# A third PSUM buffer for picked pairs, one bank for all turned blocks, and turns made by ordinary products

## The chip, the cores and the metric

The kernel runs on one core of a Trainium2 chip. The metric is the device time of one execution in microseconds (us). Before the change it is 944.92 us, the median of 3 runs that lie between 943.25 and 945.61 us. The engines are named as in the profile: PE is TensorE's matmul stream and PEld its weight loads, DVE is VectorE, ACT is ScalarE, POOL is GpSimd, and SP issues transfers.

## The reference, cut to what matters

Two graph convolutions with a maximum over neighbours, and then a feed-forward layer in which eight experts each choose 512 rows.

```python
def _graph_conv_max(x, src, dst, W_rel, b, W_root):
    agg = jax.ops.segment_max(x[src], dst, num_segments=N)    # N = 1250 nodes, 512 features
    agg = jnp.where(jnp.isfinite(agg), agg, 0.0)
    return agg @ W_rel.T + b + x @ W_root.T                   # both matrices 512 x 512
h = relu(_graph_conv_max(layernorm(x), ..., W1_rel, b1, W1_root))   # 41250 edges
h = relu(_graph_conv_max(h, ..., W2_rel, b2, W2_root))
x = x + h
probs = softmax(layernorm(x) @ Wr, axis=0)                    # over the nodes, 8 experts
vals, idx = top_k(probs.T, 512)
out_e = gelu(selected @ W1 + b1) @ W2 + b2                    # 512 -> 256 -> 512, for each expert
x = x + scatter_add(vals * out_e, idx)
```

## The kernel before, in words

After a preparation (edges per node, nodes ranked by degree, lists of neighbours), the nodes stand in ten blocks of 128 rows. Each of the two layers goes through the ten blocks, so block k runs from 0 to 19; the profile's lines for both layers are the same, as the code is written out twice by a Python loop.

The maximum over the neighbours of a block comes by two ways that meet at its end. **Picked pairs:** the table of all nodes stands in SBUF in ten chunks of 125 rows, each as three bf16 parts. For each chunk two neighbours of every row are picked by a product of a 0/1 selector with the chunk: `pairs` (L1156 to L1167) makes for pair j six products of 512 columns, three parts for each of two neighbours, into a buffer of two PSUM banks, and DVE takes the maximum of it with `acc` (`pe_pair`, L891). There are ten pairs to a block and two buffers, `pp0` and `pp1`, used in turn, so PE may start a pair only when DVE has taken the one before the last. **Gathered pairs:** the other neighbours are fetched by POOL's indirect transfers, two rows' lists at a time (L838), into a ring of six pairs of slots, and DVE takes their maximum into `accg` (`pool_pair`, L902). SP counts landings and passes them on (`ready`); DVE gives slots back (`done`).

The order of a block on each engine is written out by hand. On DVE (`vec_tile`): the first pair together with three gathered lists (`first_three`, L908, L920), pairs 1 to 5 with a small step of the block before in between (L925 in the first layer, L940 to L947 and a start of a reciprocal root in the second), a run of gathered pairs whose number depends on the block, then pairs 6 to 9 with two gathered pairs in between, and `merge` (L976 to L990), which writes `agg` and raises `fin`. On PE (`pe_tile`): pairs 0 and 1, the turn of the `agg` of the block before (`neighbours`), half its product with the weights (L1136), pair 2, the other half, pairs 3 and 4, the turn of the block's own rows (`root`), pair 5, the product of the own rows (`root_product`, L1122 and L1124), pairs 6 to 9, and in the second layer the turn of the normalized rows (`turn_rows`) and the router's product (`logits`, L1149).

A **turn** is the helper `four` (L1101 to L1105): four PE transposes of 128 by 128 in f32 that fill one PSUM bank, which ACT then copies to SBUF (L1208, L1213, L1263). Own rows and normalized rows go to `pt0`, the aggregate to `pt1`, both banks of `prow`; `pg`, its third bank, gathers the block's product. The bank `pl` holds the router's logits. After the layers the feed-forward part uses the same helper: for each of seven experts `turn` (L1546 on) turns four blocks of fetched rows by way of `pt0` and `pt1`, DVE copies them out (L1544), and `up` (L1563) and `down` (L1576) follow on PE.

The eight banks of PSUM are thus: two buffers of two banks each, three in `prow`, and `pl`.

Of the kernel before, what the change touches and what calls it, by code (L numbers as in the profile page):

```python
# [6 lines left out]
ALU, ACT, AX = mybir.AluOpType, mybir.ActivationFunctionType, mybir.AxisListType  # L7

P = 128
# [5 lines left out]
NQ = -(-N // P)  # L15
# [25 lines left out]
KP = 2  # L41
TC = NC * KP
PAIRS = TC // 2
# [32 lines left out]
def build(nc, x, src, dst, w1_rel, b1, w1_root, w2_rel, b2, w2_root, wr, fw1, fb1, fw2, fb2, out):  # L76
    with ExitStack() as ctx:
# [3 lines left out]
        def ps(name, shape, dt=F32):  # L81
            return ctx.enter_context(nc.psum_tensor(name, shape, dt))
# [23 lines left out]
        hot = weights[:, 4 * C * D:4 * C * D + NC * 3 * D // 2].bitcast(BF16).rearrange("p (c w d) -> p c w d", c=NC, w=3)  # L106
# [134 lines left out]
        pt0, pt1, pg = (prow[:, 512 * i:512 * i + 512] for i in range(3))  # L241
        pp = [ps("pp0", [P, 2, 512]), ps("pp1", [P, 2, 512])]
        ph, po = ([pp[i][:, u, :] for u in range(2)] for i in range(2))
        pl = ps("pl", [P, 512])

        names = """x dst small dnx gt gfree gedge gmax edge general w fw fw2 tab src dstf rec recs xs
# [508 lines left out]
        for l in range(2):  # L755
# [131 lines left out]
            def pe_pair(k, j):  # L887

                v.wait_ge(S["pairs"], k * PAIRS + (j + 1))
                v.wait_ge(S["pa"], k * PAIRS + j)  # L890
                v.tensor_tensor(acc[:, :, :], acc[:, :, :], pp[j % 2][:, :, :], ALU.max).then_inc(S["pa"], 1)  # L891

            def in_ring(slot):

                return ring.rearrange("p (h a) d -> p h a d", a=2)[:, bass.ds(slot % SUBS, 1), :, :]\
                    .rearrange("p h a d -> p (h a) d")
# [7 lines left out]
            def first_three(k, lo):  # L904

                v.wait_ge(S["ready"], first_pair + lo + (FLYING + 1))
                v.wait_ge(S["pairs"], k * PAIRS + 1)
                v.tensor_tensor(acc[:, :, :], in_ring(lo), pp[0][:, :, :], ALU.max).then_inc(S["pa"], 1)  # L908
                v.wait_ge(S["pa"], k * PAIRS + 1)
                v.sem_inc(S["apart_v"], 1)  # L910
                if k % NQ == HEAVY:
                    v.wait_ge(S["ready"], first_pair + lo + (FLYING + 2))
                    v.wait_ge(S["done"], first_pair + lo + SUBS)
                    v.scalar_tensor_tensor(accg, carry[:, :].unsqueeze(1).to_broadcast([P, 2, D]), cap[:, :],
                                           in_ring(lo + 1), ALU.min, ALU.max).then_inc(S["done"], 2)
                    pool_pair(lo + 2)
                else:
                    v.wait_ge(S["ready"], first_pair + lo + (FLYING + 3))
                    v.wait_ge(S["done"], first_pair + lo + SUBS)
                    v.tensor_tensor(accg, in_ring(lo + 1), in_ring(lo + 2), ALU.max).then_inc(S["done"], 3)  # L920
# [74 lines left out]
            def vec_tile(k):  # L995
                q = k % NQ
                both = v.value_load(both1[0:1, q:q + 1], min_val=MINP // 2 - 2, max_val=NQ * LCAP // 2 * 64)
                lo, m = both // 64, both % 64
                if k:
                    v.wait_ge(S["fin"], k)  # L1000
                    v.sem_inc(S["apart_v"], 1)
                if k == 0:
                    v.wait_ge(S["pairs"], 1)
                    v.tensor_copy(acc[:, :, :], pp[0][:, :, :]).then_inc(S["pa"], 1)
                    for j in range(1, PAIRS):
                        pe_pair(k, j)
                    v.wait_ge(S["ready"], first_pair + lo + (FLYING + 2))
                    v.wait_ge(S["done"], first_pair + lo + SUBS)
                    v.tensor_tensor(accg, in_ring(lo), in_ring(lo + 1), ALU.max).then_inc(S["done"], 2)
                    pool_pair(lo + 2)  # L1010
                    with v.Fori(3, m) as i:
                        pool_pair(lo + i)
                    pool_pair(lo + m)
                    pool_pair(lo + m + 1)
                elif k == NQ:
                    rest(0)
                    rest(1)
                    lowest(0)
                    rest(2)
                    lowest(1)  # L1020
                    rest(3)
                    lowest(2)
                    first_three(k, lo)
                    for j in range(1, PAIRS):
                        if j + 3 < NC:
                            rest(j + 3)
                        if j + 2 < NC:
                            lowest(j + 2)
                        pe_pair(k, j)
                        if j == 6:  # L1030
                            with v.Fori(3, m) as i:
                                pool_pair(lo + i)
                        if j == 7:
                            pool_pair(lo + m)
                        if j == 8:
                            pool_pair(lo + m + 1)
                else:
                    first_three(k, lo)
                    pe_pair(k, 1)
                    pe_pair(k, 2)  # L1040
                    if l:
                        add_and_moments(q - 1)
                        pe_pair(k, 3)
                        guess(q - 1)
                    else:
                        pe_pair(k, 3)
                    pe_pair(k, 4)
                    if l == 0 and q:
                        clamp(q - 1)
                    pe_pair(k, 5)  # L1050
                    with v.Fori(3, m) as i:
                        pool_pair(lo + i)
                    pe_pair(k, 6)
                    pe_pair(k, 7)
                    pool_pair(lo + m)
                    pe_pair(k, 8)
                    pool_pair(lo + m + 1)
                    pe_pair(k, 9)
                v.wait_ge(S["done"], first_pair + lo + m + (SUBS + 2))
                v.sem_inc(S["apart_v"], 1)  # L1060
                merge(k)
# [38 lines left out]

            def four(dst_bank, in_, event):  # L1101
                for c in range(C):
                    ins = t.transpose(dst_bank[:, c * P:c * P + P], in_[:, c * P:c * P + P], ident[:, :])  # L1103
                ins.then_inc(S[event], 1)

            def root(k):

                if k == 0:
                    t.wait_ge(S["xs"], 16 * NQ)
                if k:  # L1110
                    t.wait_ge(S["rTe"], k)
                if k >= NQ:
                    t.wait_ge(S["h"], k - NQ + 1)
                four(pt0, own_row[k % NQ], "rT")

            def root_product(k, cs):

# [8 lines left out]
            def neighbours(k):  # L1126

                t.wait_ge(S["fin"], k + 1)
                four(pt1, agg, "aT")

            def neighbours_product(k, cs=range(C)):

# [7 lines left out]
            def turn_rows(q):  # L1140

                t.wait_ge(S["xn"], q + 1)
                four(pt0, xin, "nT")

            def logits(q):

# [6 lines left out]
            def pairs(k, js):  # L1153

                u = k % 2
                for j in js:  # L1156
                    if j == 0:
                        t.wait_ge(s_hot[u], k // 2 * 2 + 2)
                    if j > 1 or k:
                        t.wait_ge(S["pa"], k * PAIRS + (j - 1))  # L1160
                    if k == NQ:
                        t.wait_ge(S["hl"], j + 1)
                    for i in range(KP):
                        for w in range(3):
                            ins = t.matmul(pp[j % 2][:, i, :], sel[u][:, j * KP + i, :], hot[:, j, w, :],  # L1165
                                           start=w == 0, stop=w == 2)
                    ins.then_inc(S["pairs"], 1)  # L1167

# [36 lines left out]
            def own_rows(k):  # L1205

                a.wait_ge(S["rT"], k + 1)
                a.activation(rootT[:, :, :].rearrange("p c m -> p (c m)"), pt0, ACT.Copy).then_inc(S["rTe"], 1)  # L1208

            def aggregate(k):  # L1210

                a.wait_ge(S["aT"], k + 1)
                a.activation(aggT[:, :, :].rearrange("p c m -> p (c m)"), pt1, ACT.Copy).then_inc(S["aTe"], 1)  # L1213

            def hidden_rows(q):

# [41 lines left out]
            def turned(q):  # L1258

                a.wait_ge(S["xn"], q + 1)  # L1260
                a.dma_start(xnd[q * P:q * P + P, :], xin[:, :]).then_inc(S["xns"], 16)
                a.wait_ge(S["nT"], q + 1)
                a.activation(own_row[q], pt0, ACT.Copy).then_inc(S["nTe"], 1)  # L1263
                a.wait_ge(S["lg"], q + 1)
                a.activation(LT[:, q * P:q * P + P], pl[:, 0:P], ACT.Copy).then_inc(S["lge"], 1)

# [405 lines left out]
```

## Time and profile before

| what | value |
|---|---|
| time, median of 3 runs | 944.92 us (943.25 to 945.61) |
| profiled execution, its own time | 944.64 us |
| its span, first to last instruction | 942.8 us |
| PE busy | 706.4 us (75%) |
| DVE busy | 680.4 us (72%) |
| POOL busy | 552.9 us (59%) |
| ACT busy | 269.9 us (29%) |
| mean granted clock of PE | 0.913 of 2.4 GHz |

The first layer's blocks lie at about 128 to 414 us of the span, the second's at about 438 to 740 us, the choice of rows up to about 818 us, and the experts after it. A busy share is a mean over these stages; in none of them is an engine's whole-run share the reason for the time. A PE row of an f32 product counts two records for each product, one of a transpose counts one.

### The profile page before, as it was taken

What the parts mean: (1) busy time and instruction counts of PE and PEld (TensorE: products, weight loads), DVE (VectorE), ACT (ScalarE), POOL (GpSimd) and SP (SyncE); (2) the same over time, 40 slices, a digit from 0 to 9 for tenths busy, and PEclk for the clock granted to TensorE, in tenths of its full rate; (3) what the DMA queues carried; (4) which work ended last, traced back from release to release, by engine and by line L of the source; (5) the groups of instructions that cost most, each with busy time, mean ns of one, the idle gap of its engine ahead of it and who ended that gap; (6) DMA issues with size and microseconds to landing.
All of it is one profiled execution on the core that took longest, in us unless ns stands there. A gap on an engine that the chain in (4) does not pass through costs nothing.

```text
span 942.8 us, 9702 instructions
## 1 busy us (share of the span) xinstructions
PE 706.4 (75%) x2541; PEld 321.9 (34%) x2541; DVE 680.4 (72%) x1232; ACT 269.9 (29%) x389; POOL 552.9 (59%) x537
## 2 busy tenths in 40 slices
PE   0219566887688898863697958887887698899996
PEld 0106222333233333321243423343443353354442
DVE  3679857888788878854988988888898697933120
ACT  0356260222022222202444224422442132022222
POOL 5654427767777776755656677667666000765644
PEclk9858877999799999977999979998999799899999
DMA  5816437767777676648556767677756300696746
GB/s 138 248 13 204 124 122 217 216 174 207 218 218 206 181 215 182 207 162 237 168 166 209 235 190 247 210 229 233 219 162 174 101 1 1 184 251 109 136 79 87
DMA packets 64771, 162.18 MB, mean 172 GB/s; under 512 B 16384, under 2 KB 20756, under 8 KB 64710
## 3 DMA queue, kind: packets, MB, share of 16 engines
q0 software_dynamic: 40448, 124.74, 48.2%
q1 hardware_dynamic: 17004, 17.16, 6.5%
q10 hardware_dynamic: 7272, 19.74, 6.2%
q8 instruction: 20, 0.33, 0.1%
q14 instruction: 27, 0.21, 0.1%
HBM read 143.37 MB, written 18.11 MB: 171 GB/s over the span
## 4 chain that ended last, share of the span: by engine, by line
PE 38%; DVE 30%; issue 14%; DMA 7%; ACT 5%; POOL 4%; DVEq 2%; POOLq 0%; ACTq 0%; SPq 0%
PE pp L1165 9%; DVE acc L891 7%; PE prow L1136 7%; DVE weights L902 6%; PE pp L1563 5%; DMA mem<-tab,ic 5%; PE pp L1576 5%; PE prow L1103 3%; PE prow L1124 3%; POOL mem L838 2%; DVE mem L1403 2%; PE pp L1346 1%; DVE acc L976 1%; DVE acc L978 1%; ACT aggT L1213 1%
## 5 line engine op out<-in xcount | busy, mean ns | idle before, releaser
L838 POOL DMA_INDIRECT mem<-tab,ic x372 | 395.5, 1063 | 193.8 <-issue 120.1
L1165 PE MATMUL pp<-weights,slots 128*128 128x512 bf16 x1200 | 305.1, 404 | 99.2 <-DVE acc L891 75.4
L891 DVE TENSOR_TENSOR acc<-acc,pp 128x1024 f32<-128x1024 f32 x180 | 219.1, 1217 | 32.1 <-PE pp L1165 25.3
L1165 PEld LDWEIGHTS pp<-weights,slots 128*128 128x128 bf16 x1200 | 116.9, 102 | 287.5 <-DVE acc L891 99.2
L902 DVE TENSOR_TENSOR weights<-weights,mem 128x1024 f32<-128x1024 f32 x129 | 158.1, 1225 | 18.0 <-DVE weights L902 11.7
L1136 PE MATMUL prow<-weights,aggT 128*128 128x512 f32 x160 | 82.7, 644 | 13.7 <-ACT aggT L1213 13.7
L1124 PE MATMUL prow<-weights,rootT 128*128 128x512 f32 x160 | 74.0, 605 | 0.0
L1615 POOL DMA_INDIRECT out<-mem,node_of x28 | 44.1, 1576 | 41.7 <-ACT mem L1593 35.3
L1604 POOL DMA_INDIRECT mem<-xnd,slot_of x20 | 22.0, 1099 | 77.2 <-DVE weight_of L1538 71.5
L1544 DVE COPY weights<-prow 128x512 f32<-128x512 f32 x28 | 18.0, 686 | 67.2 <-PE prow L1103 67.0
L1213 ACT ACTIVATE aggT<-prow 128x512 f32<-128x512 f32 x20 | 11.9, 597 | 171.4 <-PE prow L1103 171.4
L699 ACT ACTIVATE slots<-slots,npcol 128x2560 bf16<-128x2560 bf16 x20 | 48.4, 2420 | 9.8 <-DVE mem L656 9.7
L1563 PE MATMUL pp<-weights 128*128 128x512 f32 x112 | 49.3, 593 | 0.9 <-DVE weights L1544 0.9
L1576 PE MATMUL pp<-weights,mem 128*128 128x512 f32 x112 | 49.3, 593 | 0.8 <-ACT mem L1584 0.8
L701 ACT ACTIVATE slots<-slots,ones 128x2560 bf16<-128x2560 bf16 x20 | 48.6, 2429 | 0.7
L1136 PEld LDWEIGHTS prow<-weights,aggT 128*128 128x128 f32 x160 | 30.6, 202 | 44.2 <-issue 22.9
L1208 ACT ACTIVATE rootT<-prow 128x512 f32<-128x512 f32 x20 | 11.9, 596 | 111.1 <-PE prow L1103 111.1
L1124 PEld LDWEIGHTS prow<-weights,rootT 128*128 128x128 f32 x160 | 28.7, 189 | 33.2 <-issue 33.2
L920 DVE TENSOR_TENSOR weights<-mem 128x1024 f32 x17 | 20.9, 1228 | 22.4 <-SPq L805 17.9
L501 PE MATMUL pp<-ident,weights 128*128 128x128 f32 x64 | 11.4, 361 | 29.7 <-ACT weights L503 21.3
L1593 ACT ACTIVATE mem<-pp,weight_of 128x512 f32<-128x512 f32 x28 | 19.2, 687 | 45.9 <-PE pp L1576 45.9
L908 DVE TENSOR_TENSOR acc<-mem,pp 128x1024 f32<-128x1024 f32 x19 | 23.2, 1221 | 11.6 <-DVE agg L990 4.6
(349 smaller groups left out, 822.7 us busy)
## 6 DMA issues: line engine op xcount, KB each, us to landing
slots<-ttd ACTq DMA_DIRECT2D x20, 640.0 KB, 6.1
mem<-tab,ic POOLq DMA_INDIRECT x372, 3.8
weights<-in_L_ffn_W SPq DMA_DIRECT2D x9, 512.0 KB, 6.1
weights<-in_L_ffn_W ACTq DMA_DIRECT2D x7, 512.0 KB, 4.1
xnd<-xin ACTq DMA_DIRECT2D x10, 256.0 KB, 3.1
mem<-in_x SPq DMA_DIRECT2D x2, 1120.0 KB
tab<-mem SPq DMA_DIRECT2D x1, 2240.0 KB
weights<-in_L_gnn_W_rel SPq DMA_DIRECT2D x2, 1024.0 KB, 12.7
```

The source lines that it names most:

```text
L699: a.activation(sel[u], sel[u], ACT.Abs, bias=npcol[:, :]).then_inc(s_hot[u], 1)
L701: a.activation(sel[u], sel[u], ACT.Relu, bias=ones[:, 0:1], scale=-1.0).then_inc(s_hot[u], 1)
L838: g.indirect_dma_start(ring[:, h * PAIR + k, :], None, tables[l], bass.IndirectOffsetOnAxis(ic[:, j * PAIR + k:j * PAIR + k + 1], 0))\
L891: v.tensor_tensor(acc[:, :, :], acc[:, :, :], pp[j % 2][:, :, :], ALU.max).then_inc(S["pa"], 1)
L902: v.tensor_tensor(accg, accg, in_ring(slot), ALU.max).then_inc(S["done"], 1)
L1103: ins = t.transpose(dst_bank[:, c * P:c * P + P], in_[:, c * P:c * P + P], ident[:, :])
L1124: t.matmul(pg, rootT[:, c, :], wroot[l][:, c, :], start=False, stop=False)
L1136: ins = t.matmul(pg, aggT[:, c, :], wrel[l][:, c, :], start=False, stop=c == C - 1)
L1165: ins = t.matmul(pp[j % 2][:, i, :], sel[u][:, j * KP + i, :], hot[:, j, w, :], start=w == 0, stop=w == 2)
L1563: ins = t.matmul(pp[0][:, f, :], w1s[:, i + 1, c, f * P:f * P + P], rowsT[i % 2][:, c, :], start=c == 0, stop=c == C - 1)
L1576: ins = t.matmul(pp[1][:, b % 2, :], hidden[i % 2][:, f, b * P:b * P + P], w2s[:, i + 1, f, :], start=f == 0, stop=f == FC - 1)
L1615: g.indirect_dma_start(out, bass.IndirectOffsetOnAxis(node_of[:, i + 1, b:b + 1], 0), own_row[i % 2 * 4 + b], None, compute_op=ALU.add).th ...
```

## The change

The two banks that were `pt0` and `pt1` become a third pair buffer during the layers. Pair number n, counted over all blocks, goes to buffer n mod 3, and PE waits for the pair three before it to be taken, where it waited for the pair two before it. All turns inside the layers (own rows, aggregate, normalized rows) go to the bank `pl`, which the logits use as well; so the turn of the aggregate waits for the copy of the logits before it (`lge`), and at the end of the first layer for the copy of the own rows. The order of the instructions on PE, DVE and ACT stays as it is. The helper `four` makes its four blocks by ordinary f32 products with the identity as the moving operand, where it made PE transposes; this holds for every use of it, also for the 28 turns of the experts, which keep their banks.

```diff
@@ -241,6 +241,7 @@
         pp = [ps("pp0", [P, 2, 512]), ps("pp1", [P, 2, 512])]
+        buffers = [pp[0][:, :, :], pp[1][:, :, :], prow[:, 0:1024].rearrange("p (u d) -> p u d", u=2)]
         pl = ps("pl", [P, 512])
@@ pe_pair
-                v.tensor_tensor(acc[:, :, :], acc[:, :, :], pp[j % 2][:, :, :], ALU.max).then_inc(S["pa"], 1)
+                v.tensor_tensor(acc[:, :, :], acc[:, :, :], buffers[(k * PAIRS + j) % 3], ALU.max).then_inc(S["pa"], 1)
...
@@ four
-                    ins = t.transpose(dst_bank[:, c * P:c * P + P], in_[:, c * P:c * P + P], ident[:, :])
+                    ins = t.matmul(dst_bank[:, c * P:c * P + P], in_[:, c * P:c * P + P], ident[:, :], start=True, stop=True)
@@ root
-                four(pt0, own_row[k % NQ], "rT")
+                four(pl[:, :], own_row[k % NQ], "rT")
@@ neighbours
                 t.wait_ge(S["fin"], k + 1)
-                four(pt1, agg, "aT")
+                if k == NQ - 1:
+                    t.wait_ge(S["rTe"], NQ + 1)
+                if k > NQ:
+                    t.wait_ge(S["lge"], k - NQ)
+                four(pl[:, :], agg, "aT")
@@ turn_rows
-                four(pt0, xin, "nT")
+                four(pl[:, :], xin, "nT")
@@ pairs
-                    if j > 1 or k:
-                        t.wait_ge(S["pa"], k * PAIRS + (j - 1))
+                    if j > 2 or k:
+                        t.wait_ge(S["pa"], k * PAIRS + (j - 2))
...
-                            ins = t.matmul(pp[j % 2][:, i, :], sel[u][:, j * KP + i, :], hot[:, j, w, :],
+                            ins = t.matmul(buffers[(k * PAIRS + j) % 3][:, i, :], sel[u][:, j * KP + i, :], hot[:, j, w, :],
                                            start=w == 0, stop=w == 2)
...
```

The parts left out are the first pair of a block (L908, L1004), which reads its buffer by the same rule, and ACT's copies (L1208, L1213, L1263), which read `pl`.

## Rows read from the trace of the kernel before

**Rows 1.** The page's chain that ended last: shares of the span by engine.

```profile
PE 38%; DVE 30%; issue 14%; DMA 7%; ACT 5%; POOL 4%; DVEq 2%; POOLq 0%; ACTq 0%; SPq 0%
```

**Rows 2.** Stretches, block and experts: length; PE, PEld, DVE, ACT, POOL busy (count); clock.

```profile
276.00:302.40 26.40, 22.23 (x85) 9.38 (x85) 22.43 (x20) 6.54 (x5) 19.06 (x19) 1.00 0.71 211
...
818.00:943.00 125.00, 112.30 (x373) 54.45 (x371) 28.68 (x63) 28.86 (x42) 71.03 (x55) 0.99 0.70 139
```

**Rows 3.** Waits of the whole run: us in total, times, longest us.

```profile
PE pp L1165 <- DVE acc L891: 75.4, 37, 11.0
...
DVE acc L891 <- PE pp L1165: 25.3, 30, 4.1
```

**Rows 4.** Timeline of PE, 276 to 287 us: start, us, instruction, [idle before <-releaser].

```profile
276.00 0.66 PE L1103 MATMUL prow<-ident,agg 128*128 128x128 f32 x4 [0.63 <-DVE agg L983]
277.35 1.98 PE L1136 MATMUL prow<-weights,aggT 128*128 128x512 f32 x4 [0.69 <-ACT aggT L1213]
279.17 1.46 PE L1165 MATMUL pp<-weights,slots 128*128 128x512 bf16 x6
...
282.18 2.75 PE L1165 MATMUL pp<-weights,slots 128*128 128x512 bf16 x12
284.77 0.60 PE L1103 MATMUL prow<-ident,mem 128*128 128x128 f32 x4
285.21 1.46 PE L1165 MATMUL pp<-weights,slots 128*128 128x512 bf16 x6
```

**Rows 5.** Timeline of DVE, five places in the layers: start, us, instruction, [idle before].

```profile
254.51 1.27 DVE L920 TENSOR_TENSOR weights<-mem 128x1024 f32 x1 [2.73 <-SPq L805]
...
283.67 2.54 DVE L891 TENSOR_TENSOR acc<-acc,pp 128x1024 f32<-128x1024 f32 x2 [1.68 <-PE pp L1165]
...
286.70 1.22 DVE L891 TENSOR_TENSOR acc<-acc,pp 128x1024 f32<-128x1024 f32 x1
...
407.49 1.22 DVE L891 TENSOR_TENSOR acc<-acc,pp 128x1024 f32<-128x1024 f32 x1 [0.38 <-PE pp L1165]
...
628.18 0.69 DVE L940 SCALAR_TENSOR_TENSOR mem<-prow,mem 128x512 f32<-128x512 f32 x1 [0.31 <-PE prow L1136]
```

**Rows 6.** Timeline of PE, 617 to 618 us: the router's product and what follows.

```profile
617.00 1.16 PE L1149 MATMUL pl<-mem,wrx 128*128 128x128 f32 x8 [0.69 <-ACT mem L1263]
617.99 1.24 PE L1165 MATMUL pp<-weights,slots 128*128 128x512 bf16 x5
```

**Rows 7.** Timeline of PE, 828 to 832 us: the turns of one expert.

```profile
828.88 1.07 PE L1103 MATMUL prow<-ident,mem 128*128 128x128 f32 x8
830.30 1.25 PE L1103 MATMUL prow<-ident,mem 128*128 128x128 f32 x8 [0.35 <-DVE weights L1544]
831.39 1.02 PE L1576 MATMUL pp<-weights,mem 128*128 128x512 f32 x2
```

**Rows 8.** Timeline of PE around the end of a first-layer block.

```profile
298.20 1.46 PE L1165 MATMUL pp<-weights,slots 128*128 128x512 bf16 x6 [0.93 <-DVE acc L891]
300.38 1.47 PE L1165 MATMUL pp<-weights,slots 128*128 128x512 bf16 x6 [0.72 <-DVE acc L891]
302.48 0.66 PE L1103 MATMUL prow<-ident,agg 128*128 128x128 f32 x4 [0.63 <-DVE agg L983]
```

**Rows 9.** Timeline of PE: two idle times, and a chain at half clock.

```profile
205.25 5.75 PE L1165 MATMUL pp<-weights,slots 128*128 128x512 bf16 x18 [2.69 <-DVE acc L891]
...
413.42 0.81 PE L1103 MATMUL prow<-ident,agg 128*128 128x128 f32 x4 [2.73 <-DVE agg L983]
...
471.13 3.14 PE L1136 MATMUL prow<-weights,aggT 128*128 128x512 f32 x4 [0.69 <-ACT aggT L1213]
474.07 2.04 PE L1165 MATMUL pp<-weights,slots 128*128 128x512 bf16 x6
```

**Rows 10.** Stretches right behind those idle times: busy us, then PE's granted clock.

```profile
205.60:208.90 3.30, 3.30 (x10) 1.17 (x8) 3.24 (x4) 0.00 (x0) 2.43 (x3) 0.50 0.72 188
...
413.80:420.60 6.80, 6.11 (x10) 2.57 (x9) 0.00 (x0) 0.60 (x1) 1.90 (x2) 0.50 0.46 185
```

More of the change, by code:

```diff
@@ L907, in first_three @@
                 v.wait_ge(S["pairs"], k * PAIRS + 1)
-                v.tensor_tensor(acc[:, :, :], in_ring(lo), pp[0][:, :, :], ALU.max).then_inc(S["pa"], 1)
+                v.tensor_tensor(acc[:, :, :], in_ring(lo), buffers[k * PAIRS % 3], ALU.max).then_inc(S["pa"], 1)
                 v.wait_ge(S["pa"], k * PAIRS + 1)
@@ L1003, in vec_tile @@
                     v.wait_ge(S["pairs"], 1)
-                    v.tensor_copy(acc[:, :, :], pp[0][:, :, :]).then_inc(S["pa"], 1)
+                    v.tensor_copy(acc[:, :, :], buffers[0]).then_inc(S["pa"], 1)
                     for j in range(1, PAIRS):
@@ L1207, in own_rows @@
                 a.wait_ge(S["rT"], k + 1)
-                a.activation(rootT[:, :, :].rearrange("p c m -> p (c m)"), pt0, ACT.Copy).then_inc(S["rTe"], 1)
+                a.activation(rootT[:, :, :].rearrange("p c m -> p (c m)"), pl[:, :], ACT.Copy).then_inc(S["rTe"], 1)
             def aggregate(k):
                 a.wait_ge(S["aT"], k + 1)
-                a.activation(aggT[:, :, :].rearrange("p c m -> p (c m)"), pt1, ACT.Copy).then_inc(S["aTe"], 1)
+                a.activation(aggT[:, :, :].rearrange("p c m -> p (c m)"), pl[:, :], ACT.Copy).then_inc(S["aTe"], 1)
             def hidden_rows(q):
@@ L1262, in turned @@
                 a.wait_ge(S["nT"], q + 1)
-                a.activation(own_row[q], pt0, ACT.Copy).then_inc(S["nTe"], 1)
+                a.activation(own_row[q], pl[:, :], ACT.Copy).then_inc(S["nTe"], 1)
                 a.wait_ge(S["lg"], q + 1)
```

## The prediction

> **What bounds the kernel now.** The chain of waits comes first: PE holds 38% of it and DVE 30% [rows 1], so two engines share the end and the question is who waits for whom, stage by stage. The view by stretches answers it in part [rows 2]: in a block of the first layer DVE is busy for 22.4 of 26.4 us and PE for 22.2, at the full clock; among the experts PE is busy for 112 of 125 us and DVE for 29. So the experts are PE's, and the layers are DVE's with PE close behind. The view of waits shows both directions [rows 3]: PE waited 75.4 us for DVE to take a pair, DVE waited 25.3 us for PE to make one. The first number is what a third buffer attacks directly, but it is idle time of the engine that has time to spare; only the second, and what PE does late, moves the end.
>
> The timeline says where DVE's 25.3 us lie. In a usual first-layer block DVE waits 1.68 us, and it does so for pair 3 [rows 5]. Before that pair PE runs without a single wait for DVE [rows 4]: turn of the aggregate at 276.00, ACT's copy (0.69 us of idle), half the product at 277.35, pair 2 at 279.17, the other half, pairs 3 and 4 at 282.18, turn of the own rows at 284.77, pair 5 at 285.21. DVE reaches pair 5 only as PE ends it: 285.21 + 1.46 = 286.67 against 286.70 [rows 4, 5]. From `fin` to pair 5 a first-layer block is therefore paced by PE's own stream, behind no buffer; after pair 5 it is paced by DVE.
>
> **The change part by part: the turns.** A turn by transposes costs PE 0.66 us alone (276.00) and 285.21 - 284.77 = 0.44 us in a running stream [rows 4]. The trace has an ordinary f32 product of the same shape, 128 by 128 with 128 columns, four to a group: the router's product. It takes 1.16 us alone and 617.99 - 617.00 = 0.99 us until the next work starts [rows 6], with eight records for four products where a turn has four. So a turn as products costs 0.50 us more alone and 0.55 us more in a stream. Were products no dearer than transposes the term would be 0; the row is of the same shape, type and engine, and I take it.
>
> A rule of the Trainium skill speaks to the same price: "TensorE: Matmul & The Clock Gate", section Terms, says that the transpose mode makes f32 four times faster. The rows show a factor of two and a quarter at most; what a factor of four would make of the time stands as a rival below.
>
> *Experts.* Four turns of one expert lie in a row, at 828.88 and 830.30, with 0.35 us of waiting for DVE's copies in between, and `down` starts at 831.39: 2.51 us [rows 7]. With products PE is the slower side: 4 x 0.99 = 3.96 us, the copies fall under it, and the expert pays 1.45 us. PE is on the path throughout this stage [rows 2], and nothing else there is late enough to hide it. Six such groups give 8.7 us; the first expert's turns lie partly beside DVE's last work of the stage before, so I count half, 0.7. Sum 9.4 us.
>
> *First layer.* In a usual block the aggregate's turn delays pair 3 by 0.50 and the own rows' turn delays pair 5 by another 0.55; DVE waits at both places already, so 1.05 us pass through. I count six blocks, the third and the five from the sixth on: 6.3 us. The fourth and fifth are paced by gathers (at 254.51 DVE waits 2.73 us for a landing [rows 5]), and under such a wait a turn is free: 0. The first block has only the own rows' turn, 0.55; the second has its aggregate's turn at half clock, an estimate of twice 0.50, plus 0.55: 1.5. Sum 8.4 us. At the end of the layer the last aggregate's turn starts as the clock falls [rows 9, 10]: again 1.0 us by the same estimate, with nothing beside it.
>
> *Second layer.* Here DVE adds the block before between pairs 2 and 3 and waits only 0.31 us for PE's product [rows 5], so the aggregate's turn passes in full (0.50); pair 5 is not waited for, and of the own rows' 0.55 I count 0.15 (ends: 0 and 0.55). Six blocks at 0.65 give 3.9; the two paced by gathers and one that starts late give 0. After the last block the aggregate's turn (0.50) and the turn of the last normalized rows (1.0 at half clock, same estimate) are on the path. Sum 5.4 us.
>
> **The third buffer and the shared bank.** Between `fin` and pair 5 PE waits for no buffer, so the third one brings nothing there. It brings something where PE made pairs 8 and 9 late at half clock after a long run of gathered pairs: DVE's wait of 0.38 at 407.49 [rows 5] is the larger of two in that block, and I count 0.55 us in each of three such blocks: -1.7 us. Elsewhere PE runs ahead and then stands, at no gain. The shared bank adds waits of PE for ACT: for the copy of the logits, which PE makes a whole pair of products before the aggregate is due (617.99 and on [rows 6]), and at the end of the first layer for the own rows, which fall in PE's idle 2.73 us [rows 9]. Behind each stand the aggregate's product and the next pairs, and DVE behind these; I take 0, and the bound is one copy and its way, 0.69 us [rows 6], at eleven places: 7.6 us.
>
> **What the new freedom does to the clock.** At the end of a first-layer block PE now makes the next block's pairs 0 and 1 at 298.20 and 300.38, each as DVE frees a buffer, and then stands 0.63 us before the turn at 302.48 [rows 8]. With three buffers pair 1 needs what pair 0 needs now, so it starts at 298.2 and ends at about 299.6, and PE stands for some 2.8 us before `fin`. The trace has two idle times of that size, 2.69 and 2.73 us [rows 9], and behind both the granted clock is 0.50 [rows 10]. What follows `fin` is exactly the stretch that PE paces. Its price: half the aggregate's product and pair 2 took 3.14 and 2.04 us in a half-clock chain [rows 9] against 1.98 and 1.46 [rows 4], 1.7 us together. Bounds: no block hit, 0; eight blocks hit, 14 us, and more where the half clock lasts longer. I take three hits, 5.1 us, nearer to the low end because more products in the turns fill some of the idle time.
>
> **Sum**, against the profiled execution's own 944.6 us: experts 9.4, first layer 8.4 + 1.0, second layer 5.4, buffer -1.7, clock 5.1: +27.6, which is 972.2. That execution lies 0.3 us under the median of the runs, so 972.5.
>
> **The rivals.**
> *The layers hide their turns* (chance 0.14). The third buffer lets PE be early everywhere, and only turns with nothing beside them are paid: experts 9.4, the ends of the layers 2.5. For it: PE's 75.4 us of idle [rows 3]. Against it: the stretch of [rows 4] has no wait for a buffer to shorten. 944.9 + 11.9 = 956.8.
> *The clock is hit in most blocks* (0.17). Seven hits of about 2.6 us (between 1.7 and a whole chain at half clock) instead of three of 1.7: +13 on the forecast, 985. For it: both idle times of this size were followed by it. Against it: the more PE works in the turns, the less it stands.
> *Faster* (0.05). DVE's waits for pairs, 25.3 us [rows 3], go because PE is always a pair ahead, at pair 3 as well; against them the experts and the ends of the layers, 11.9. 944.9 - 25.3 + 11.9 = 931.5. It decides from 11.9 us on: about half of DVE's waits must go. The 1.68 us at pair 3 recur in six blocks, and there PE is not held by a buffer, which speaks against it.
> *Products cost as little as transposes* (0.05): turns 0, buffer -1.7, clock 0 to 5: 943 to 948. Only if the price of the router's product came from its accumulation rather than from its shape.
> *A turn costs four times as much* (0.03): 4 x 0.44 = 1.76 us, 1.32 more instead of 0.55; the turns' 24.2 us become 58, and the time 1006. That is what the Trainium skill's factor of four would give.
>
> **How the numbers follow.** The forecast, 964 to 980, has 0.56. The range of 956 to 987 takes in the hidden layers and the clock's rival and leaves out the faster case, the cheap products and the fourfold price, some 0.13, and the tails of the others. No change means within 0.3%, about 2.8 us, which is what a measurement can tell. Faster by more: 0.05. Within: 0.04, from the cheap products. Slower: 0.91.
>
> **What would show it.** In the new profile the turns have eight records for four products, and 1.1 to 1.2 us alone; four turns of an expert take about 4.0 us from the first to `down`; a usual first-layer block takes about 27.4 us; DVE's wait for pair 3 is about 2.2 us instead of 1.68, and one of about 0.5 appears at pair 5; PE's wait for DVE's pairs moves from before pairs 0 and 1 to before `fin`, 2 to 3 us in one piece, and some of those are followed by a clock of 0.50. The prediction is wrong if the turns' rows are no longer than before, if DVE's waits for pairs fall as a whole, or if the experts' groups grow by less than 1 us.

## The result, and the profile after

The changed kernel takes 985.0 us (median of 10 runs, 976.2 to 994.3) against 943.3 us before (median of 10): slower, ratio 1.0408 [1.0381, 1.0434]. The ratio leaves out runs more than 1.5% above the fastest, so it lies under 984.98/943.26 = 1.0442. The forecast of 972 us was 13 us too low, inside its range; the rival "the clock is hit in most blocks", at 985, is what happened, and the range held because it took that rival in. The profiled execution of after took 990.5 us, 5.5 us over the median, so it holds more of what makes this kernel slow than a usual run.

Where the time went, by stages of the two profiled executions (each bounded by the first and last DVE instructions of the stage, us; the two kernels on the right come with the experiments):

| stage | before | after | two buffers | filled |
|---|---|---|---|---|
| first layer, first pair to last `fin` | 284.5 | 305.5 | 292.9 | 290.4 |
| between the layers | 24.5 | 25.0 | 23.4 | 25.3 |
| second layer | 301.0 | 312.8 | 305.0 | 303.4 |
| choice of experts | 79.9 | 83.8 | 84.4 | 83.3 |
| experts | 124.0 | 132.8 | 132.7 | 132.8 |

The first layer lost 21.0 us where the forecast had 8.4 and a share of the clock's 5.1; the experts lost 8.8 against 9.4. The chain that ended last moved towards PE, which had 38% before [rows 1]:

```profile
PE 43%; DVE 30%; issue 14%; ACT 4%; DMA 4%; POOL 3%; DVEq 2%; ACTq 0%; POOLq 0%; SPq 0%
```

The waits of the whole run (us in total, times, longest us), to be read against [rows 3]:

```profile
DVE acc L892 <- PE pp L1170: 43.8, 25, 4.1
...
PE pl L1104 <- DVE agg L984: 35.0, 10, 7.9
...
PE pp L1170 <- DVE acc L892: 34.1, 10, 9.7
...
DVE acc L892 <- PE prow L1170: 18.2, 14, 3.5
...
PE prow L1170 <- DVE acc L892: 2.8, 3, 1.4
```

The same view of before has for the aggregate's turn in the first layer:

```profile
PE prow L1103 <- DVE agg L983: 15.4, 10, 7.6
```

A pair lies in `pp` or, in the third buffer, in `prow`, so DVE's wait for pairs is now 43.8 + 18.2 = 62.0 us where it was 25.3. PE's wait for a buffer halved, from 75.4 to 34.1 + 2.8 = 36.9 us. That idle time did not go to work: in the first layer alone PE stands 35.0 us ahead of the aggregate's turn, where it stood 15.4, and over the whole span it is idle for 988.5 - 755.3 = 233.2 us, against 942.8 - 706.4 = 236.4.

PE's timeline around one first-layer block's end (start, us, instruction, [idle before <-releaser]), the place of [rows 4, 8]:

```profile
278.70 1.46 PE L1170 MATMUL prow<-weights,slots 128*128 128x512 bf16 x6
280.00 1.46 PE L1170 MATMUL pp<-weights,slots 128*128 128x512 bf16 x6
284.25 2.08 PE L1104 MATMUL pl<-ident,agg 128*128 128x128 f32 x8 [2.79 <-DVE agg L984]
287.01 3.64 PE L1141 MATMUL prow<-weights,aggT 128*128 128x512 f32 x4 [0.69 <-ACT aggT L1218]
...
290.49 1.46 PE L1170 MATMUL pp<-weights,slots 128*128 128x512 bf16 x6
```

The next block's pairs 0 and 1 run back to back at 278.70 and 280.00, as forecast, and then PE stands 2.79 us. Before, the same idle time came in three pieces, 0.93, 0.72 and 0.63 us, 2.28 in all [rows 8]. What follows now runs slowly: the turn takes 2.08 us (1.16 in a block at full clock), and the first half of the aggregate's product 3.64 us where it took 1.98 [rows 4]. DVE pays for it at the next pairs (timeline of DVE, same block):

```profile
291.99 1.22 DVE L892 TENSOR_TENSOR acc<-acc,pp 128x1024 f32<-128x1024 f32 x1 [3.07 <-PE pp L1170]
...
295.00 1.22 DVE L892 TENSOR_TENSOR acc<-acc,prow 128x1024 f32<-128x1024 f32 x1 [1.79 <-PE prow L1170]
...
298.48 1.22 DVE L892 TENSOR_TENSOR acc<-acc,pp 128x1024 f32<-128x1024 f32 x1 [0.59 <-PE pp L1170]
```

It waits for three pairs, 3.07 + 1.79 + 0.59 = 5.45 us, where it waited 1.68 us in all [rows 5]. Only part of that is the slowness. In a block that kept its speed DVE waits for the same three pairs:

```profile
381.69 1.22 DVE L892 TENSOR_TENSOR acc<-acc,pp 128x1024 f32<-128x1024 f32 x1 [0.49 <-PE pp L1170]
384.70 1.22 DVE L892 TENSOR_TENSOR acc<-acc,prow 128x1024 f32<-128x1024 f32 x1 [1.79 <-PE prow L1170]
...
388.18 1.22 DVE L892 TENSOR_TENSOR acc<-acc,pp 128x1024 f32<-128x1024 f32 x1 [0.59 <-PE pp L1170]
```

There it is 0.49 + 1.79 + 0.59 = 2.87 us, about what the prediction named for the longer turns; the other 5.45 - 2.87 = 2.58 us belong to the slow stretch.

Is the slowness the clock? The view by windows shows it. Here are the 6.8 us behind the `fin` of blocks 1 to 8 of the first layer (length; busy us and count of PE, PEld, DVE, ACT, POOL; then PE's granted clock, DMA share, GB/s). A clock of 1.00 is 2.4 GHz, 0.50 is 1.2 GHz, and a value between is a mean over time at both. The `fin` of block 0 is left out: behind it PE runs at 0.50 before the change as well, after 7.60 us of idle.

```profile
185.80:192.60 6.80, 6.07 (x19) 2.90 (x20) 3.58 (x3) 0.60 (x1) 3.88 (x5) 0.75 0.61 176
216.30:223.10 6.80, 6.02 (x19) 2.94 (x20) 4.89 (x5) 0.60 (x1) 5.27 (x6) 0.75 0.66 188
255.00:261.80 6.80, 6.02 (x16) 2.75 (x17) 3.62 (x4) 0.60 (x1) 4.88 (x6) 0.59 0.75 230
284.20:291.00 6.80, 6.07 (x15) 3.38 (x16) 3.58 (x3) 0.60 (x1) 3.87 (x5) 0.54 0.60 166
314.20:321.00 6.80, 6.06 (x13) 3.26 (x14) 3.58 (x4) 0.60 (x1) 5.28 (x6) 0.51 0.69 193
347.40:354.20 6.80, 6.08 (x16) 2.76 (x17) 3.57 (x3) 0.60 (x1) 5.28 (x6) 0.57 0.68 197
376.50:383.30 6.80, 6.09 (x23) 3.19 (x24) 4.80 (x4) 0.60 (x1) 1.96 (x3) 1.00 0.39 121
403.90:410.70 6.80, 6.06 (x23) 3.16 (x24) 4.80 (x4) 0.60 (x1) 5.16 (x6) 1.00 0.72 202
```

Six of the eight run below full clock. The column to look at beside it is PE's count: its busy time is 6.0 to 6.1 us in every row, but 23 records of products pass at full clock and 13 to 19 in the others. A busy share alone would have hidden this. Before, all eight have 1.00, as in these two of them:

```profile
185.31:192.11 6.80, 6.06 (x21) 2.84 (x22) 4.80 (x4) 0.97 (x2) 3.86 (x5) 1.00 0.67 207
...
383.36:390.16 6.80, 6.06 (x21) 2.84 (x22) 4.80 (x4) 0.97 (x2) 5.17 (x6) 1.00 0.76 241
```

The experts' turns answer [rows 7]. In PE's timeline four of them follow one another without an idle time:

```profile
884.36 1.14 PE L1104 MATMUL prow<-ident,x2t 128*128 128x128 f32 x8
885.34 1.06 PE L1104 MATMUL prow<-ident,rootT 128*128 128x128 f32 x8
886.28 1.16 PE L1104 MATMUL prow<-ident,aggT 128*128 128x128 f32 x8
887.28 1.06 PE L1104 MATMUL prow<-ident,xnT 128*128 128x128 f32 x8
888.17 5.32 PE L1581 MATMUL pp<-weights,mem 128*128 128x512 f32 x12
```

From the first to `down` they take 888.17 - 884.36 = 3.81 us (2.51 before, 3.96 forecast), with eight records for four products.

### The profile page after: what moved, and what is told of

Same layout as the page of the kernel before. It is cut to its first block, busy times and chain, and to the rows that moved or that the text cites. A ratio compares the mean times of both kernels' runs of the same rounds, so it can differ in the third digit from the quotient of the medians.

```text
span 988.5 us, 10336 instructions
## 1 busy us (share of the span) xinstructions
PE 755.3 (76%) x2853; PEld 376.4 (38%) x2853; DVE 680.5 (69%) x1232; ACT 269.8 (27%) x389; POOL 550.7 (56%) x537
## 4 chain that ended last, share of the span: by engine, by line
PE 43%; DVE 30%; issue 14%; ACT 4%; DMA 4%; POOL 3%; DVEq 2%; ACTq 0%; POOLq 0%; SPq 0%
PE prow L1141 8%; DVE acc L892 7%; PE pp L1170 7%; DVE weights L903 6%; PE pp L1568 5%; PE pp L1581 4%; PE pl L1104 4%; PE prow L1170 3%; PE prow L1125 3%; DMA mem<-tab,ic 3%; PE prow L1104 3%; DVE mem L1408 2%; POOL mem L839 1%; DVE acc L979 1%; PE pp L1351 1%
## 5 line engine op out<-in xcount | busy, mean ns | idle before, releaser
L1170 PE MATMUL pp<-weights,slots 128*128 128x512 bf16 x804 | 205.6, 401 | 65.0 <-DVE acc L892 34.1
L892 DVE TENSOR_TENSOR acc<-acc,pp 128x1024 f32<-128x1024 f32 x120 | 146.0, 1217 | 47.3 <-PE pp L1170 43.8
L1170 PEld LDWEIGHTS pp<-weights,slots 128*128 128x128 bf16 x804 | 80.4, 102 | 188.3 <-issue 61.9
L1141 PE MATMUL prow<-weights,aggT 128*128 128x512 f32 x160 | 99.4, 757 | 13.7 <-ACT aggT L1218 13.7
L1170 PE MATMUL prow<-weights,slots 128*128 128x512 bf16 x396 | 101.3, 394 | 5.0 <-DVE acc L892 2.8
L892 DVE TENSOR_TENSOR acc<-acc,prow 128x1024 f32<-128x1024 f32 x60 | 73.0, 1217 | 19.7 <-PE prow L1170 18.2
L1104 PE MATMUL pl<-ident,agg 128*128 128x128 f32 x160 | 28.1, 329 | 52.4 <-DVE agg L984 35.0
L1218 ACT ACTIVATE aggT<-pl 128x512 f32<-128x512 f32 x20 | 11.9, 597 | 194.7 <-PE pl L1104 194.7
L1170 PEld LDWEIGHTS prow<-weights,slots 128*128 128x128 bf16 x396 | 39.5, 101 | 63.2 <-issue 20.5
L1104 PEld LDWEIGHTS pl<-ident,agg 128*128 128x128 f32 x160 | 23.8, 227 | 61.3 <-DVE agg L984 39.8
L1213 ACT ACTIVATE rootT<-pl 128x512 f32<-128x512 f32 x20 | 11.9, 597 | 123.7 <-PE pl L1104 123.7
```

The costliest lines, as they stand in the source:

```text
L892: v.tensor_tensor(acc[:, :, :], acc[:, :, :], buffers[(k * PAIRS + j) % 3], ALU.max).then_inc(S["pa"], 1)
L1104: ins = t.matmul(dst_bank[:, c * P:c * P + P], in_[:, c * P:c * P + P], ident[:, :], start=True, stop=True)
L1141: ins = t.matmul(pg, aggT[:, c, :], wrel[l][:, c, :], start=False, stop=c == C - 1)
L1170: ins = t.matmul(buffers[(k * PAIRS + j) % 3][:, i, :], sel[u][:, j * KP + i, :], hot[:, j, w, :], start=w == 0, stop=w == 2)
```

## The experiments

After the result the theory was this (A in the expectations): the third buffer gathers PE's idle time ahead of `fin` into one piece, the clock falls behind it, and what follows `fin` is the stretch that PE paces. Its rivals were that the loss is the dearer turns alone (B) and that the shared bank holds PE up (C). All runs against before, with 95% intervals:

| kernel | turns by | pair buffers | order around `fin` | us | ratio |
|---|---|---|---|---|---|
| after | products | 3 | as before | 985.0 | 1.0408 [1.0381, 1.0434] |
| two_buffers | products | 2 | as before | 968.3 | 1.0228 [1.0186, 1.0271] |
| transposes | transposes | 3 | as before | 965.4 | 1.0236 [1.0207, 1.0264] |
| shared_bank | transposes | 2 | as before | 944.0 | 1.0001 [0.9986, 1.0016] |
| filled | products | 3 | idle time filled | 965.6 | 1.0239 [1.0202, 1.0276] |
| filled_transposes | transposes | 3 | idle time filled | 943.2 | 0.9995 [0.9976, 1.0014] |
| ahead_products | products | 3 | pair 2 ahead | 948.1 | 1.0039 [1.0023, 1.0056] |
| pair2_ahead | transposes | 3 | pair 2 ahead | 927.1 | 0.9823 [0.9794, 0.9852] |
| pair3_between | transposes | 3 | pairs 2 and 3 moved | 926.0 | 0.9811 [0.9786, 0.9836] |

Differences between two kernels are given below as the difference of their ratios times 943.3 us; those of the medians lie within 4 us of them.

**Transposes again, the rest of the change kept.**

```diff
-                    ins = t.matmul(dst_bank[:, c * P:c * P + P], in_[:, c * P:c * P + P], ident[:, :], start=True, stop=True)
+                    ins = t.transpose(dst_bank[:, c * P:c * P + P], in_[:, c * P:c * P + P], ident[:, :])
```

> The changed kernel with the turns as PE transposes again; third buffer and shared bank stay. Theory A (the third buffer pools PE's idle time ahead of fin, half clock follows, and this is the part of the loss that the turns don't explain): the turns' term of 24 us goes, of it 9 among the experts, and some 14 to 19 us of half clock stay in the layers: 957 to 963 us, with PE standing 2.5 to 3.3 us ahead of most fins and the clock at 0.50 behind them. Theory B (the longer turns alone make the loss, by their own length and by what they push late): 942 to 946 us. Theory C (PE's waits for the shared bank): 985 less the turns, and the waits are seen ahead of the turns.

Measured: 965.4 us, 2.4 us above theory A's range: what the turns don't explain is larger than was expected. The rival that the turns alone cost the time is out: with cheap turns the third buffer and the shared bank are still 22 us slower than before. PE's timeline shows the same idle time and the same slow product behind it:

```profile
279.79 0.66 PE L1104 MATMUL pl<-ident,agg 128*128 128x128 f32 x4 [2.80 <-DVE agg L984]
281.14 2.92 PE L1141 MATMUL prow<-weights,aggT 128*128 128x512 f32 x4 [0.69 <-ACT aggT L1218]
283.85 2.26 PE L1170 MATMUL pp<-weights,slots 128*128 128x512 bf16 x6
```

The idle time is 2.80 us with transposes and 2.79 with products, so the dearer turns fill none of it. In this execution all eight windows behind the same `fin` lie below full clock, seven at 0.75 and one at 0.50; these are the first of the seven and the one at 0.50:

```profile
184.24:191.04 6.80, 6.06 (x16) 2.62 (x17) 3.98 (x4) 0.60 (x1) 3.87 (x5) 0.75 0.61 174
213.82:220.62 6.80, 6.06 (x12) 2.59 (x13) 4.86 (x4) 0.60 (x1) 5.22 (x6) 0.50 0.68 195
```

**Products kept, two buffers again.**

```diff
-                v.tensor_tensor(acc[:, :, :], acc[:, :, :], buffers[(k * PAIRS + j) % 3], ALU.max).then_inc(S["pa"], 1)
+                v.tensor_tensor(acc[:, :, :], acc[:, :, :], buffers[j % 2], ALU.max).then_inc(S["pa"], 1)
...
-                    if j > 2 or k:
-                        t.wait_ge(S["pa"], k * PAIRS + (j - 2))
+                    if j > 1 or k:
+                        t.wait_ge(S["pa"], k * PAIRS + (j - 1))
```

The first pair of a block and PE's writes go by the same rule.

> The changed kernel with two pair buffers and the old waits for them; turns as products into the shared bank stay. Theory A: only the turns are paid, 24 us on 943: 965 to 969 us, with about as many stretches of half clock in the layers as before. Theory B: 983 to 986 us, since the third buffer has no part in the loss. Theory C: 983 to 986 us with waits ahead of the turns.

Measured: 968.3 us. PE's idle time is in pieces again, and the product behind the turn has its old length:

```profile
276.89 1.47 PE L1170 MATMUL pp<-weights,slots 128*128 128x512 bf16 x6 [0.72 <-DVE acc L892]
278.99 1.16 PE L1104 MATMUL pl<-ident,agg 128*128 128x128 f32 x8 [0.63 <-DVE agg L984]
280.84 1.98 PE L1141 MATMUL prow<-weights,aggT 128*128 128x512 f32 x4 [0.69 <-ACT aggT L1218]
```

All eight windows have 1.00. So the third buffer by itself costs 0.0180 x 943.3 = 17 us with products, some 5 us to either side by the two intervals.

**Three buffers, the idle time filled.** Products that nobody reads go into `pl` ahead of each wait for `fin` except at a layer's last block: nine of 512 columns in the first layer, four in the second. The waits for the bank's copies come first.

```diff
-                t.wait_ge(S["fin"], k + 1)
...
+                if k % NQ < NQ - 1:
+                    for i in range(4 if l else 9):
+                        t.matmul(pl[:, :], sel[(k + 1) % 2][:, i, :], hot[:, 0, 0, :], start=True, stop=True)
+                t.wait_ge(S["fin"], k + 1)
```

> The changed kernel, and ahead of each wait for fin PE makes products of 512 columns that nobody reads, into the free shared bank: nine in the first layer (about 1.9 us at the full clock), four in the second, none at a layer's last block. They add work and take nothing away. Theory A: PE no longer stands for 2 to 3 us, the clock stays up, and 14 to 19 us come back in the layers: 966 to 972 us. Theories B and C: no gain, 984 to 990 us.

Measured: 965.6 us, 16 us faster than after by adding work (0.0169 x 943.3, some 4 us to either side). This is the run that tells the clock from the buffers, which it leaves as they are. PE's timeline:

```profile
274.20 2.11 PE L1135 MATMUL pl<-weights,slots 128*128 128x512 bf16 x9
277.16 1.16 PE L1104 MATMUL pl<-ident,agg 128*128 128x128 f32 x8 [0.85 <-DVE agg L984]
279.00 1.99 PE L1144 MATMUL prow<-weights,aggT 128*128 128x512 f32 x4 [0.69 <-ACT aggT L1221]
280.82 1.46 PE L1173 MATMUL pp<-weights,slots 128*128 128x512 bf16 x6
```

0.85 us of idle are left, the product is back at 1.99 us, and the eight windows all have 1.00, for instance:

```profile
277.11:283.91 6.80, 6.07 (x23) 3.17 (x24) 4.80 (x4) 0.60 (x1) 5.28 (x6) 1.00 0.70 199
```

**The same with transposes.** The fill of the run above and the transposes of the first run together.

> Third buffer and shared bank as in the change, turns as transposes, and the products that nobody reads ahead of fin (nine in the first layer, four in the second, none at a layer's last block). If the loss is the sum of the turns' length and of the half clock behind the pooled idle time, and nothing else, both are gone here and the time is the kernel before's: 942 to 947 us. If the third buffer or the shared bank cost something besides the clock, it stays here: 950 us or more.

Measured: 943.2 us, no change from before. The third buffer with a clock that holds is thus worth nothing in this order, and with transposes the fill gives back 0.0241 x 943.3 = 23 us, all that was lost.

**The shared bank by itself.** Transposes, two buffers, all turns in `pl`.

> Two pair buffers and transposes as before the change; only the bank for all turns is the changed kernel's, with its added waits. Theory of the prediction: PE's waits for ACT's copies fall in time that it has, 942 to 946 us. Rival: each costs up to 0.69 us at eleven places, up to 952 us.

Measured: 944.0 us, ratio 1.0001. The waits for the copies cost nothing that can be measured; C is out. This run and the one with two buffers differ in the turns alone: 0.0227 x 943.3 = 21 us (24.4 by the medians).

**Real work in place of the unread products.** With three buffers pair 2 can be made ahead of the wait for `fin`, which was moved from behind the first half of the aggregate's product. Turns by transposes.

```diff
-                pairs(k, (0, 1))
+                pairs(k, (0, 1, 2))
...
-                pairs(k, (2,))
```

> Turns as transposes, third buffer and shared bank as in the change, and pair 2 is made ahead of the wait for fin instead of behind half the aggregate's product. Theory A, taken further: the freed time ahead of fin is filled with work, PE stands about 0.6 us there as before the change, and the way from fin to pair 3 loses a pair of 1.3 us; DVE waited 1.68 us there in six blocks of the first layer and 0.3 us in the second: 10 to 12 us under the kernel before, 930 to 934 us. Rival: the order does not matter and it is as long as the kernel with transposes alone, 942 to 963 us.

Measured: 927.1 us, faster than both kernels, and by 3 us more than the expectation. Timeline of PE and DVE:

```profile
271.83 0.65 PE L1104 MATMUL pl<-ident,agg 128*128 128x128 f32 x4 [0.63 <-DVE agg L984]
273.17 3.70 PE L1141 MATMUL prow<-weights,aggT 128*128 128x512 f32 x8 [0.69 <-ACT aggT L1217]
276.71 1.46 PE L1170 MATMUL prow<-weights,slots 128*128 128x512 bf16 x6
...
278.30 1.22 DVE L892 TENSOR_TENSOR acc<-acc,prow 128x1024 f32<-128x1024 f32 x1 [0.48 <-PE prow L1170]
```

The idle time ahead of the turn is 0.63 us, the clock is 1.00 in all eight windows, and DVE waits 0.48 us for the pair behind the product where it waited 1.68 [rows 5]. Its waits for pairs come to 8.3 + 1.7 = 10 us in the whole run, against 25.3. This block takes 25.3 us from turn to turn (271.83 to 297.11) where it took 302.48 - 276.00 = 26.5 [rows 4, 8].

**The same order with products.**

> Pair 2 made ahead of fin, as in the run with that order, but with the turns as products. If a turn's price is a term of its own that stands beside the clock's, 22 to 24 us come on top of that run's 927 us: 949 to 951. If filling PE's idle time hides the turns of the layers too, only the experts' 8.8 us and the ends come on top: 936 to 940 us.

Measured: 948.1 us, 0.0216 x 943.3 = 20 us over the last run (21.0 by the medians), slightly under the expectation. The turns keep their price in another order, and with them the faster kernel is 0.4% slower than before.

**One pair more.** In the first layer pair 3 also moves, between the two halves of the aggregate's product.

```diff
+                if l == 0:
+                    pairs(k, (3,))
                 if q:
                     neighbours_product(k - 1, (2, 3))
-                pairs(k, (3, 4))
+                pairs(k, (3, 4) if l else (4,))
```

> As the kernel with pair 2 ahead of fin and transposes, and in the first layer pair 3 is made between the two halves of the aggregate's product, 1.7 us earlier. In that kernel DVE still waits about 0.5 us for pair 3 in the blocks that PE paces; with that gone in five to six blocks the time is 2 to 3 us lower: 924 to 926 us. Rival: pair 4, which moves behind the second half, is then the late one by as much, and nothing is won: 926 to 928 us.

Measured: 926.0 us. Against 927.1 that is inconclusive: DVE's waits for pairs are 7.8 + 1.9 us instead of 8.3 + 1.7, and the intervals overlap.

## Why the prediction was right in part and missed its point

By its own terms. The measured account is a walk over three runs: shared bank +0.1 us (1.0001), products +21.4 (1.0228), third buffer +17.0 (1.0408); together 38.5. The forecast had 0, 24.2 and 5.1 - 1.7 = 3.4. By the intervals the products' term is uncertain by some 4 us and the buffer's by some 5.

*Price of a turn: right.* Products were forecast at 1.16 us alone and 0.99 in a stream; the profile has 1.16 alone, and the experts' turns follow one another 0.89 to 1.00 us apart. The fourfold price and the equal price are both out.

*Experts: right.* Forecast 9.4 us, measured 132.8 - 124.0 = 8.8; a group takes 3.81 us instead of 3.96.

*First layer's turns: the sum right, its parts not.* With two buffers and full clock the stage is 292.9 - 284.5 = 8.4 us longer, the forecast's number. But the second block gave 0.1 us instead of 1.5, and the two that were thought to be paced by gathers 0.7 each instead of 0. The six usual ones gave 6.0 together instead of 6.3: 0.7 to 1.0 each, and 1.7 in one. Two misses cancel, which the sum alone would have hidden: a gather that is waited for once in a block does not make the rest of that block free.

*Second layer's turns: right inside, off at both layers' ends.* The layer grew by 4.0 us with two buffers (3.9 forecast for its blocks). Of the 1.0 us forecast at the end of the first layer nothing is seen: the stage between the layers has 23.4 us with two buffers and 25.0 in after, against 24.5. The last block's chain and the choice behind it grew by 4.4 us, where 1.5 was forecast for them; nothing lies beside that chain. Its two turns grew by 0.83 and 0.96 us (0.50 and 1.0 forecast); the other 2.63 us are its four products, 6.33 us and mostly at half clock against 3.70 at full clock before, so this part is the clock's and not the turns'.

*Shared bank: right.* 0 taken, 0.1 measured.

*The buffer's gain: not seen.* The forecast took -1.7 us. With the clock held, three buffers against two give 0.9995 against 1.0001, -0.6 us, which the intervals don't tell from zero.

*The clock: the step that failed.* It is the part "What the new freedom does to the clock". The mechanism and its place were foreseen: pairs 0 and 1 back to back, some 2.8 us of idle (2.79 measured), half clock behind it, on the stretch that PE paces. The size was not: three hits of 1.7 us were taken. The trace has six of eight in the first layer, and from `fin` to `fin`, with the same turns (after against filled), the blocks behind those six are 1.7, 1.8, 2.8, 2.6, 2.9 and 3.0 us longer, 14.7 together, 2.5 each; the two that kept the clock differ by 0.1 at most. In the second layer, where the forecast counted no hit, five of the ten aggregate turns are followed by less than the full clock, and three in the filled kernel (in both the last turn, behind the stage's end, is among them), and the layer is 312.8 - 303.4 = 9.4 us longer. The two stages' 15.1 + 9.4 = 24.5 us belong to an execution that lies 5.5 over the median; the medians of the two kernels differ by 19.4 and their ratios by 16.

Two errors of reasoning stand behind it. The number of hits was argued down "because more products in the turns fill some of the idle time". They don't: the turn waits for `fin`, so it lies behind the idle time, whatever it costs, and the transposes show 2.80 us and eight hits. And the price was taken from half the product and one pair; the turn itself (2.08 us against 1.16 in two of the six) and, with the count of 13 to 19 records for 23, the work that follows were slow as well. The rows at hand said as much: two idle times of that size were in the trace before, both followed by half clock [rows 9, 10], and eight places were going to have one. Two of two was read as three of eight. Nor were the two alone: between 128 and 740 us of that trace PE has twelve idle times of 2.69 us and more, up to 11.02, and behind each of them the clock is 0.50 within 2 us.

*A rule that bears on it.* The Trainium skill, "TensorE: Matmul & The Clock Gate", section "A second HAM failure mode: psum-queue depth-cycling", tells of a kernel in which cycling through PSUM banks leaves TensorE idle so often between groups that its clock swings between the two levels. The outcome here is of that kind, but the rows of this kernel's first layer put the cause the other way round: with two buffers PE stands often and briefly (0.72 and 0.63 us) and keeps 1.00; with three it stands seldom and long (2.79) and loses it. The measurement decides.

*The rivals.* "The clock is hit in most blocks" named the mechanism, but that it meets 985 us exactly is in part luck: its seven hits of 2.6 us are all in the first layer, where six of 2.5 were measured, it has nothing for the second, and the turns beside it were sized 24.2 us where 21.4 were measured. "The layers hide their turns" fell with the turns' measured 21 us. "Faster" named a real reserve, DVE's waits for pairs, and its objection was right for the order as it was written: PE is held there by `fin`, not by a buffer. With pair 2 moved ahead of `fin` the third buffer does take 15 of those 25.3 us.

What stays open: why two of eight idle times of the same length, 2.79 and 2.89 us, kept the full clock in after, and none in the kernel with transposes. Length alone does not decide it: in after, idle times of 2.81 and 2.92 us ahead of pairs (until 339.4 and 763.3 us) were followed by the full clock, and three of the four of 1.9 us ahead of the second layer's turns were not. That such hits come and go from run to run would explain the spread of after (976 to 994 us, where before has 943 to 946). The mean granted clocks of its executions fit that, 0.912 in the two shortest (976.2 and 981.2 us) and 0.894 to 0.899 in the five longest (990.5 to 994.3), but block by block it is not shown, since each kernel has one profiled execution.

## What to carry to other kernels

A buffer more for an engine that already waits need not remove its waiting. Here it removed next to none (236 us of PE's idle time became 233) and moved the rest: it gathered three short idle times into one long one ahead of the stretch that the engine paces. Add the buffer together with work that uses it: the same three buffers with transposes are 965 us in the old order and 927 us when one pair is made ahead of the wait. And when a trace shows an idle time of some length followed by a lower clock each time it occurs, count every place where the change will make one.

## What was not expected of the hardware

Products that nobody reads made the kernel faster: nine of 512 columns ahead of each first-layer `fin` and four in the second layer took 985.0 us to 965.6 (ratios 1.0408 and 1.0239), and 965.4 to 943.2 with transposes. They run in time in which PE stood anyway, 2.11 us for nine, and what they buy shows in this one group of PE's view by lines (busy us, mean ns of one, idle before), first of after, then of the filled kernel:

```profile
L1141 PE MATMUL prow<-weights,aggT 128*128 128x512 f32 x160 | 99.4, 757 | 13.7 <-ACT aggT L1218 13.7
```

```profile
L1144 PE MATMUL prow<-weights,aggT 128*128 128x512 f32 x160 | 85.5, 663 | 13.7 <-ACT aggT L1221 13.7
```

The same 80 products of the aggregate (two records each), with the same waits for ACT, cost 13.9 us less.
